# GpSimd takes the whole weighing of the values in the last body, and every engine's order is fitted again

## The edit

In the tail GpSimd weighs both halves of every tile of B1, B2 and B3, where VectorE weighed half 0: twelve operations of 128 x 1024 move. ScalarE no longer waits, before it copies a tile's q, k and v in the tail, for the first half's sum, and the signal of the weighed halves now counts both. The assumed durations are changed (TensorE's parts times 1.02 in the loop and 1.08 in the tail, GpSimd's additions 1.28 for 1.18, VectorE's multiplication 1.6 for 1.25), and so are the assumed landings of the transfers (5.6 for 4.3 us, 5.3 for 5.0, 3.8 for 3.3, 7.2 for 6.0, 4.0 for 3.2). The load of the bias (`ke`) waits for the one before it to have landed. All strings in `ORDER`, of all six sorts of bodies and all engines, are new; of them the diff shows the loop's for GpSimd and the tail's for VectorE and GpSimd.

```diff
@@ -238,6 +238,11 @@
 
 
 def parts(s):
+    slower = 1.08 if s[0] in TAIL else 1.02
+    return [(e, d * slower if e == "pe" else d) for e, d in parts_at_full_clock(s)]
+
+
+def parts_at_full_clock(s):
 
...
         return [("pe", .45), ("act", .6)] if late else [("pe", .24), ("act", .38)]
     if k == "ob" and stage in TAIL:
-        adds = [("pool", 1.18)] * (s[3] == 1) + [("dve", .62)] * (s[3] > 1)
+        adds = [("pool", 1.28)] * (s[3] == 1) + [("dve", .62)] * (s[3] > 1)
         if s[3] == NE // EG - 1:
...
@@ -301,11 +306,11 @@
     if k == "bp":
         return [("pe", 1.0), ("act", .5), ("pool", 2.4)]
     if k == "bq":
-        return [("pool", 2.85) if s[3] and stage == "B" else ("dve", 1.25), ("dve", 1.21)]
+        return [("pool", 2.85) if s[3] and stage == "B" else ("dve", 1.6), ("dve", 1.21)]
     if k == "bx":
         return [("dve", .4), ("dve", .42), ("act", .41), ("dve", .62)]
     if k == "bv":
-        return [("pool", 2.85) if s[3] or stage == "B" else ("dve", 1.25), ("dve", 1.21)] + [("dve", .3)] * s[3]
+        return [("pool", 2.85), ("dve", 1.21)] + [("dve", .3)] * s[3]
     assert k == "br"
     return [("pe", 1.2), ("dve", .69)]
...
-            (("A", "kw", (half - 1) // 4, (half - 1) % 4 // 2), 4.3)] * (s[3] % 2 == 0 and half > 0)
+            (("A", "kw", (half - 1) // 4, (half - 1) % 4 // 2), 5.6)] * (s[3] % 2 == 0 and half > 0)
...
-        return [(("A", "ss", s[2] // 2), 0), (("A", "ke", t, p // 4), 5.0)]
+        return [(("A", "ss", s[2] // 2), 0), (("A", "ke", t, p // 4), 5.3)]
     elif k == "kw":
         t, h = s[2:]
-        return [(g_step(t, 2 * h + 1), 0)] + [(("A", "ke", t - 1, h), 5.0)] * (t > 0)
+        return [(g_step(t, 2 * h + 1), 0)] + [(("A", "ke", t - 1, h), 5.3)] * (t > 0)
     elif k == "ke":
         t, h = s[2:]
-        return [(("A", "kw", t, h), 4.3)] + [(("A", "s", (t - 1) * HP + 4 * h + 3), 0)] * (t > 0)
+        n = [(("A", "kw", t, h), 5.6)] + [(("A", "s", (t - 1) * HP + 4 * h + 3), 0)] * (t > 0)
+        return n + [(("A", "ke", t - 1 + h, 1 - h), 5.3)] * (t + h > 0)
     elif k == "xl":
...
         if e >= 4:
-            return [((maker(stage, s[2], e - 4), "bc", s[2], e - 4), 3.3)]
-        return [((stage, "gt"), 6.0)]
+            return [((maker(stage, s[2], e - 4), "bc", s[2], e - 4), 3.8)]
+        return [((stage, "gt"), 7.2)]
...
-        return [(("Q", "xl"), 3.2)]
+        return [(("Q", "xl"), 4.0)]
...
-        return [(ends(x, *slot_last(s[3])), 3.3) for x in befores(s[0])]
+        return [(ends(x, *slot_last(s[3])), 3.8) for x in befores(s[0])]
...
     "loop": {
...
         "pool": (
-            "f4efaf7bcd2gh3j2ih2khj2kh3j2kh3j2bkfcf4d2f4bfcf3d2f2bfcd2gh2ihj2hkh2jhjhkhj2hkh2j2kf4"
+            "af3ef9bcdgh2ihj2hkdh2jhjhkhj2kh3jbjkfcf3dfdf3bfcf2dfdf3bfcd2ghih2j2hkh2jhjkh2jhjkh2j2kf4"
         ),
...
     "tail": {
...
         "dve": (
-            "aoaya2pzaAa2qraqaBCaDrasEaFtGuvw2bxH2bHb2Hc4q2r2HstuvdHeHw2HxHfh2gHqHrqrisjtkHlmunHhHvhw2xH2hq2hr2st"
-            "h2uvaw2xa3JIoJKaKpJ2a3K2q2r2astuvaLayw2axaza2MAqrqaBCMrstDEFuGvMwMwxb2cMcMq2r2stMuvMwbHwxcbcH2qrqrst"
-            "uvHdw2xH3IoHepHh2fHgqrqijrkHslmtnuvHh2Hw2xhHhqHrqrstHuvhwhawxa4qrqarstauvJ2aw2aKxaJ2K2a2KqrqarstuvLa"
-            "w2xaMaIyzAMBCDbEcbFMcGbM3cbM2cH2dH6h2H4h2H4J2KJ2KhK2LhNMN2MNM2NhMN2MhNM2"
+            "axoayzpaABaCaDaEaFa3qrqaGrasGtGuG2vb3c2vwcGbGcGq2rderstfguGhijvhGklvmwhnhG3qh2Gqr2h2satua4vGavwGa3qr"
+            "qrastuIaIaJvJaIvwIaHJoapJaq2rKxrstyub2LzbvcLcbABCvwDEL2FcqrqrstcuL2v2LwLdGq2rGrGstuG2vGvwGhGq2r2stuh"
+            "G3v2wGHeofgG2ijpklmh2Gnq2rh2rstuGavh2vwa2qrqarstua2vavwIa2Iaqrqarstua3J2I2v2waJ2aqrqrstuvbKbvwbcHxLb"
+            "yzcLc2ABCDELFLdL4GhG3hG7hG3hG2IJI2J2IJhKhMLM2LhMLMLhMLMLML2"
         ),
         "act": (
...
         "pool": (
-            "agaja2haka7ilhl4ilblchldel2efclilcel2heflecefle2fia3ga2ha4ia2jmhaka3n2amoin2mohmn2oin2olhl2ilcl2gblh"
-            "edcl2eflielelchfelcelflie2falha5ia3ha4iama2jkn2monmnon2mon2ol5clel2clefl3e2l3fclemcmn2onmnoefmnenenf"
-            "no2"
+            "jgaka5ha5lali2l3hl3bcdi2e2cfl2ehcelfe2fcl2e2faila2ia2lahla4i2a4ga2hjmikinmhnonmnoi2mn2on2ohcl3i2l3hl"
+            "2i2lel2elbfcdghe2fcl2e2fci2e2flahla3i2a3ha4i2a3ha2i2mjkn2momn2on2mon2ocl3el5cl4elfe2l2clfmcemn2oemn2"
+            "oefmenfnon2o"
         ),
...
         tile_halves = [(t, h) for t in range(NT) for h in range(2)]
-        b_weighed = {"B": signal("b_weighed_B", tile_halves), "T": signal("b_weighed_T", [(t, 1) for t in tiles])}
+        b_weighed = by_family("b_weighed", "BT", tile_halves)
         b_summed = by_family("b_summed", "BT", tile_halves)
...
-                     "B": signal("dve_B", list(range(1 + 3 * NT))), "T": signal("dve_T", list(range(1 + 5 * NT)))}
+                     "B": signal("dve_B", list(range(1 + 3 * NT))), "T": signal("dve_T", list(range(1 + 4 * NT)))}
...
                     elif k == "ke":
                         t, h = s[2:]
                         act.wait_ge(bias_out.sem, bias_out.at(b, (t, h)))
+                        act.wait_ge(bias_in.sem, bias_in.before(b, (t, h)))
                         act.wait_ge(probs.sem, probs.at(b if t else b - 1, (t - 1) % NT * HP + 4 * h + 3))
...
                         n = bank_of(s)
                         bt, tt = tile_before(b, s[2])
                         act.wait_ge(b_weighed[g].sem, b_weighed[g].at(bt, (tt, 1)))
-                        if g == "T":
-                            act.wait_ge(b_summed[g].sem, b_summed[g].at(bt, (tt, 0)))
                         copy(qkvb[:, :], filled_bank(n)[:, 0:3 * C]).then_inc(free[n].sem, 1)
...
                     elif k == "bv":
                         t, half = s[2:]
                         o = ato[:, t].rearrange("p (h d) -> p h d", d=DB)
-                        part -= g == "T" and half == 0
-                        if part < 0:
-                            dve.wait_ge(b_sum[g].sem, b_sum[g].at(b, t))
-                            then(weigh_v(v, half))
-                        elif part == 0:
-                            if g == "B" or half:
-                                dve.wait_ge(b_weighed[g].sem, b_weighed[g].at(b, (t, half)))
+                        if part == 0:
+                            dve.wait_ge(b_weighed[g].sem, b_weighed[g].at(b, (t, half)))
                             red(ato[:, t, half * 64:half * 64 + 64],
                                 W[:, half * 1024:half * 1024 + 1024].rearrange("p (n g) -> p n g", g=HB),
                                 ALU.add).then_inc(b_summed[g].sem, 1)
```

More of the change, by code:

```diff
@@ L266, in parts @@
     if k == "ob":
-        adds = [("pool", 1.18)] if s[3] else []
+        adds = [("pool", 1.28)] if s[3] else []
         if s[3] == NE // EG - 1:
@@ L469 @@
         "pe": (
-            "a2bac4d4e16f8gdhgdhighi2hdihgdihjihghidihghjidhgkihidighdhjighihdi2ghjhidhgkihidihghidjhgihi2ghjhihg"
-            "kihi2gh2ijhihi2jk"
+            "a2bac4d4e15fef7gdhghdihgihidghidhjighihidhigijhdhigkhihdigdhijigh2idighjhdihgkihi2dhghidjhighi2ghjhi"
+            "hgkihi2hghijhihi2jk"
         ),
         "dve": (
-            "baca2da2e2ae2a3f7gf3gf2afhfagf2a2f2gfaf3hgf2af2gf2afhfgf2a2gh"
+            "baca3dae2ae2a3f2afaf5gf2gfafaf2hgf4gf4hgf4gf2afhfagf2a2gah"
         ),
         "act": (
-            "baca3d2ad2e2fae2fgh16i8jegkjefkjkj2kejgkjefklkjkjejkgkljefkjkgej2kefklj2kjkegjkjlkefkj2kjekgkjelfkjk"
-            "jgjkjklkj2kjkjkjklkl"
+            "ba3ca2d4e2fe2fgah15ihi7gjekjefjkjkjkegjkeflkj2kjkekgj2lkefjkjkjegkefklj2kjkegjkjlkefkj2kjgek2jeflkjk"
+            "j2gkjklkj2kjk2j2klkl"
         ),
@@ L485 @@
         "pe": (
-            "klab4c2mc2d16e8fcfgcghfghghchgfgcihfgh2gchgfgihchgfjhgcgfhcghihgfghchgfgihcgfjhghchgfghcighfghfhg2ih"
-            "gfjhgh2fg2ihghgh2ij"
+            "kab4c4ld15ede7fcgfcgmhfgh2ghgcfchgighfgh2cgfigchghfjhgchfgcghihgfghchfgigchfghjhgchfgcghighfghfhg2ih"
+            "gfjhgh2gfghighgh2ij"
         ),
         "dve": (
-            "hijabklcmd2nd2ope6fe4fe2qege2fe3feqeqe2gfe5fe2gefe2fgq"
+            "hiabcd4jklmnoe2pe4feqeq2e2fe4gfe4fe3gefe5fe2gefe2fgq"
         ),
         "act": (
-            "albc4d2emfd2neg16h8fidijdeji2jijifdj2deki2jijfdijikjdejoi2jdfjidejikijfjidijikjdeji3jdfj2idkiej2i2fj"
-            "ijkjijioijijijkjoko"
+            "ablc4d2ed2fgeg14hgh2mh5idfjidejni2jijdifjdeoijkjijidifjikjdeijijfdijdejikij2fdi2jkjdeiji2jdifjijdeki"
+            "joji2fjijkji2jioj2i2jkjko"
         ),
         "pool": (
-            "bcad4"
+            "bacd4"
         ),
@@ L501 @@
         "pe": (
-            "klkmklmkl2klm2klmamk2b2lmkblbmlkmkc2lmklmlmklkc2kmd9ld4lkmdld2meme4oe3onfo2cgfhgcgfhgchpghfp2hpcgiqh"
-            "gfhrgr2gchrfhgir2crgfjhgrhchgfsrcghrihgfrghcrghfr2ighcgrfhjrghctgfhcghighfgh2fgighugfjhgh2gfgh2gigh2"
-            "ij"
+            "klkmlmk3l3kmlmam2kb2lmkbkbl2cmkclkmlkm2kl2mc2kld6kd3lmd4md2emedeklme4noeofopcgfchgoghfghphgcphfpcigq"
```

(60 more changed lines are left out.)

## The program it belongs to

```python
def _L0_attn_b_ref(x, Wq, bq, Wdown, bdown, Wup, bup, Wout, bout):
    ...
    q = apply_rope(q)
    k = apply_rope(k)
    att = jnp.einsum('bthd,btgd->bthg', q, k) / jnp.sqrt(jnp.float32(Dh))
    att = jax.nn.softmax(att, axis=-1)
    out = jnp.einsum('bthg,btgd->bthd', att, v)
    out = out.reshape(B, T, D)
    return out @ Wout + bout
...
x = L0_attn_a_X
x = x + _L0_attn_a_ref(_layernorm(x, axis=-1), ...)
x = x + _L0_ffn_ref(_layernorm(x, axis=-1), ...)
x = x + _L0_attn_b_ref(_layernorm(x, axis=-1), ...)
x = x + _L0_ffn_ref(_layernorm(x, axis=-1), ...)
return x
```

## Where the time went without the edit

| | |
|---|---|
| median of 3 runs | 3698.43 us (3691.18 to 3700.2) |
| the profiled execution's own time | 3709.31 us |
| its span in the profile | 3707.5 us |
| TensorE (PE) busy | 3310.2 us, 89% |
| VectorE (DVE) busy | 2391.3 us, 64% |
| ScalarE (ACT) busy | 2050.9 us, 55% |
| GpSimd (POOL) busy | 2023.4 us, 55% |
| mean granted TensorE clock | 0.955 |

### Its profile

One profiled execution on the slowest core, in us unless ns is written; L12 is line 12 of the kernel. 1 busy time (PEld: TensorE's weight loads), 2 busy tenths in 40 slices (PEclk: granted clock), 3 DMA queues, 4 the chain that ended last, 5 costly groups with the idle time before them and its releaser, 6 DMA issues. The chain is left out here.

```text
span 3707.5 us, 67333 instructions
## 1 busy us (share of the span) xinstructions
PE 3310.2 (89%) x18823; PEld 2015.6 (54%) x18823; DVE 2391.3 (64%) x6471; ACT 2050.9 (55%) x5273; POOL 2023.4 (55%) x1880
## 2 busy tenths in 40 slices
PE   5799998999999999999999999999998999977677
PEld 3565756564655656465565646556564655633233
DVE  2533665675657667566766756676675667798884
ACT  4576564655555565555556555555655545544345
POOL 0001354564757556475755657565565756666556
PEclk8889998999999999999999999999999999999799
DMA  6243333322424332242423324242332424221111
GB/s 163 82 146 91 118 97 97 103 87 91 127 73 132 94 104 87 90 126 76 132 89 99 95 92 126 76 132 86 102 95 88 129 77 126 84 64 46 44 48 58
DMA packets 257996, 359.02 MB, mean 97 GB/s; under 512 B 23577, under 2 KB 172442, under 8 KB 240922
## 3 DMA queue, kind: packets, MB, share of 16 engines
q10 hardware_dynamic: 176280, 209.80, 18.0%
q1 hardware_dynamic: 81282, 144.18, 13.7%
HBM read 279.47 MB, written 74.45 MB: 95 GB/s over the span
## 5 line engine op out<-in xcount | busy, mean ns | idle before, releaser
L1784 PE MATMUL bank_X<-FPT,wf 128*128 128x512 f16 x4176 | 996.2, 388 | 62.4 <-POOL FPT L1169 42.4
L1169 POOL TENSOR_TENSOR FPT<-xs,FPT 128x512 f16<-128x512 f32 x464 | 561.0, 1220 | 585.9 <-ACT FPT L1229 585.4
L1784 PEld LDWEIGHTS bank_X<-FPT,wf 128*128 128x128 f16 x4176 | 407.5, 100 | 555.1 <-issue 99.2
L1184 POOL TENSOR_TENSOR xs<-xs 128x512 f32<-128x512 f32 x324 | 417.4, 1288 | 360.4 <-DVE xs L1681 345.3
L1229 ACT ACTIVATE FPT<-xs 128x512 f16<-128x512 f32 x464 | 286.8, 626 | 545.2 <-DVE xs L1669 311.6
L1341 ACT ACTIVATE L<-L,nmx 128x256 f32<-128x256 f32 (+1 forms) x1024 | 480.2, 472 | 75.6 <-DVE nmx L1628 64.5
L1875 PE MATMUL bank_OV<-V,PT 128*128 128x64 f32 x3584 | 479.7, 277 | 37.1 <-ACT PT L1229 33.7
L1875 PEld LDWEIGHTS bank_OV<-V,PT 128*128 128x128 f32 x3584 | 466.7, 198 | 84.5 <-ACT PT L1229 41.6
L1628 DVE CUSTOM_DVE_ANT_0 L<-bank_S,E 128x256 f32<-128x256 f32 (+1 forms) x1024 | 348.7, 386 | 209.1 <-PE bank_S L1854 161.4
L1669 DVE TENSOR_TENSOR xs<-xs,bank_X 128x512 f32<-128x512 f32 x464 | 307.4, 680 | 267.6 <-DMA xs<-routing 222.6
L1229 ACT ACTIVATE PT<-bank_TP 128x512 f32<-128x512 f32 (+1 forms) x512 | 274.6, 536 | 232.4 <-PE bank_TP L1864 229.4
(11 more groups left out here) (289 smaller groups left out, 5275.8 us busy)
## 6 DMA issues: line engine op xcount, KB each, us to landing
E<-bias_scratch ACTq DMA_DIRECT2D x128, 1024.0 KB, 4.9
xs<-routing SPq DMA_DIRECT2D x464, 256.0 KB, 3.4
bias_scratch<-G ACTq DMA_DIRECT2D x128, 512.0 KB, 4.7
QT<-routing SPq DMA_DIRECT2D x48, 256.0 KB, 3.2
res_a<-in_L_attn_a_X ACTq DMA_DIRECT2D x15, 256.0 KB, 3.8
out<-res_z ACTq DMA_DIRECT2D x13, 256.0 KB, 4.4
bias_scratch<-E SPq DMA_DIRECT2D x2, 1024.0 KB, 7.4
routing<-rwT SPq DMA_DIRECT2D x29, 32.0 KB, 2.3
```

The source lines that it names most:

```text
L1169: v.tensor_tensor(out=xparts[:, e % 4, 1], in0=xs[:, e % 4], in1=xparts[:, e % 4, 0], op=ALU.subtract).then_inc(lo_pool[lane].sem, 1)
L1184: v.tensor_tensor(out=to, in0=to, in1=xs[:, part_of(t, q)], op=ALU.add).then_inc(out_adds[g]["pool"].sem, 1)
L1784: last = mm(to, w(i), xv(j), start=start and n == 0, stop=stop and n == 2)
```

## Forecast, written ahead of the run

It took TensorE to bound the kernel until the last body and VectorE in the tail. From 3698 us it took 28 for the moved weighing and 11 for the refit, 3659, and predicted 3660 us, range 3624 to 3706.

## On the chip

The kernel now needs 0.72% more time.

| | before | after |
|---|---|---|
| median of 4 runs | 3699.31 us (3691.18 to 3702.84) | 3724.49 us (3719.24 to 3726.9) |
| ratio, 95% interval | | 1.0072 [1.0055, 1.0089] |
| span of the profiled execution | 3707.5 us | 3722.8 us |
| VectorE busy | 2391.3 us | 2397.0 us |
| GpSimd busy | 2023.4 us | 2037.7 us |

The account below looks back on a forecast made before the run.

Parts of the forecast that it names:

- VectorE sets the pace of the tail: Tail, 3200 to 3600 us: VectorE, busy 338.7 of 400 us while TensorE idles 97 us, was said to set the pace.
- 28 of the 48 us: Tail: of the 48 us taken from VectorE, 28 us were counted as shorter span.
- 48 us leave VectorE: Tail: twelve weighings at a median of 4032 ns leave VectorE, 48 us of the busiest engine.
- The two weighings in a row make each tile's chain 1.6 us longer: Per-token attention in the tail: both halves serial on GpSimd, 5.6 us against 4.03, cost 19 us in all where uncovered.
- The refit gives 11 us: Steady bodies: new orders save a sixth of TensorE's 69 us of waits for low halves and copied probabilities, 11 us.
- the waits may as well move elsewhere: Steady bodies: the refit may shift TensorE's 69 us of waits to other places instead of saving 11 us.
- The way to a slower kernel that it named: Tail and loop: serial weighing costs 19 us in full, twelve bodies lose 1 us each, about 3729 us; slower had 0.11.
- The 89.47% that the prediction gives TensorE until the last body: Before the last body: TensorE bounds the kernel, busy 89.47% of the mean stretch.

## Review

### Why the prediction was wrong

The main cause: the refitted orders are worse than the old ones, in the loop and in the tail, and the move of the weighing is worth nearly nothing. With the move alone the kernel took 3700.2 us against 3701.9 (ratio 0.9994 [0.9979, 1.0009], between 8 us faster and 3 us slower); with the new orders of the start and the loop alone it was 12.4 us slower (1.0039 [1.0023, 1.0056]), with the new tail, order and move, 14.9 us slower (1.0036 [1.0019, 1.0053]), and with the tail's new order while VectorE weighed as before 18.6 us slower (1.0053 [1.0035, 1.0071]). Loop and tail together, 27 us, make the 25 us that were lost. The 12.4 us are not those of the new wait of the bias load: a loop that keeps this wait and has one operation of GpSimd moved is back at the time of before (1.0003 [0.9987, 1.0019]).

- **VectorE sets the pace of the tail (the last body), so work taken from it is time saved: the step that failed first.** VectorE was the busiest engine there, 338.7 of 400 us, and from that 28 of the 48 us taken from it were counted as time. What ends the tail is the chain of per-token attention through B1, B2 and B3, its three runs of four tiles each in the last body: in nine profiles the time from its end to the kernel's end stays between 108.5 and 113.3 us, while the time to its end runs from 355.4 to 478.9 us. The weighing is a part of this chain whichever engine does it. For the last tile the chain of work that ended last holds 4.14 us of VectorE's weighing before, and with the move alone 2.58 and 2.81 us of GpSimd's. A busy share of 85% says how much an engine has to do, not what the chain gains when a part of it changes engines.
- **48 us leave VectorE: mis-sized by more than half.** With the move alone its busy time in the tail fell by 19.5 us, from 369.5 to 350.0. The sum took twelve times the median, 4.03 us; their mean was 3.24, 38.9 us in all. And part of a 4.03 us weighing was time that VectorE stood blocked by GpSimd's own weighing, counted as busy. The shortest of the twelve took 1.95 us; the last tile's took 4.13 us, from 3581.88 to 3586.01, beside GpSimd's from 3581.40 to 3584.16, so 1.85 us of it are left behind GpSimd's end. With twice the weighing on GpSimd, other operations of VectorE stand blocked instead: the experts' multiplications grew from 1056 to 1196 ns each, and two small operations of a gate took 2.17 and 2.70 us beside two weighings and 0.23 and 0.19 us away from them.
- **The two weighings in a row make each tile's chain 1.6 us longer: wrong in sign.** The first half is summed while the second is weighed. In the last tile the time from the end of the exponentials to the last sum fell from 8.3 us (3581.2 to 3589.6) to 7.0 us with the change (3601.9 to 3608.9). Of the 8.3 us 1.2 belong to two operations of the experts between weighing and sums, so that without them the two are nearly alike. Over all twelve tiles of the tail this stretch comes to 123.1 us before and 115.4 with the move alone, 0.6 us a tile less. The whole chain with the move alone is 5.2 us shorter in the one profile that there is of it, 355.4 against 360.6; two other profiles with the old tail have 360.1 and 360.5.
- **The refit gives 11 us: wrong in sign.** The prediction said that the waits may as well move elsewhere, and they did: TensorE's wait for copied probabilities fell from 30.4 to 2.2 us, and that for GpSimd's low halves (what the 16-bit rounding of an expert's input leaves over) rose from about 58 to 84 us. (The 38.6 us that the prediction took for it left out 19.8 us of the same wait, which the profile puts down to nobody.) Most of the time that the loop lost hangs on one place: at the begin of each body GpSimd's new order puts the layer norm of per-token attention ahead of the first expert's low half. With this one operation moved the new loop took 3703.9 us against 3702.6 for before (1.0003 [0.9987, 1.0019]), where it had lost 12.4 us. How it brings the time back is open: TensorE's wait for low halves hardly fell with it, from 79.8 to 76.3 us.
- **The tail's order was left out.** No term and no rival in the prediction had a price for new orders of the tail, though all four strings of it were new. The way to a slower kernel that it named, serial weighing and a worse loop, was half right: the loop, 12 us as it said, and not the weighing. That its 3729 us lie near the measured 3724 is luck: the weighing, to which it gave 19 us, cost nothing, and the tail's order, to which it gave nothing, cost about as much.
- **What stays open.** Which parts of the tail's new order hold the chain back is not settled. With the change the second of the twelve tiles already ends 20.6 us later than before, and the last 17.7 us later, so the first tiles are where to look. Moving the gate of one router behind the second tile's sums ended that tile 8.5 us earlier, and the next tile took it all back; moving every part of the chain up by up to two places made the kernel 121 us slower than before. The clock granted to TensorE over the tail was 0.90 before and 0.87 with the change; whether that costs time or only follows from the idle time, no run separates. That the order as a whole is at fault is shown, a single place in it is not.
- **Two slips that change nothing.** The 89.47% that the prediction gives TensorE until the last body is its mean over the whole execution; and 48 less 19 is 29, not 28 us.

That VectorE and GpSimd block one another agrees with the Trainium skill, "SBUF — State Buffer", section "Who interferes with whom": it says that an operation of VectorE with two inputs in SBUF (the memory that both engines work in), or a `tensor_scalar` in a two-port mode, contends with a GpSimd operation that reads SBUF, that the later one waits for the whole of the earlier, and that a reduction doesn't contend. The trace agrees: beside two weighings of GpSimd 0.23 us became 2.17 and 0.19 us became 2.70, the latter ending at 3313.61 us, 0.05 us after the second weighing, and a sum of 128 x 1024 beside a weighing took its usual 1.22 us. No run here shows in which mode the `tensor_scalar` ran.

### What to carry to other kernels

Before work is taken off the busiest engine, ask whether that engine's busy time is its own: here a weighing that ran far over its shortest duration was waiting for the other engine, and when it was moved part of the wait went to other operations. Ask also whether the moved work leaves the chain that ends last, or only changes its engine there. Price a new static order as a risk of its own, apart from the change that it comes with, and time the two apart: here the change was neutral and its two orders cost 12 and 15 us. In a loop look first at what stands ahead of the first work of the body on each engine: here one operation of GpSimd moved there brought back 10 of the 12 us.

### What the runs showed of the hardware

- VectorE's operations of 128 x 64, 0.2 us long, took up to 2.70 us when GpSimd was weighing 128 x 1024; its sums of one input did not slow down (1.22 us).
- At the turn from one body of the loop to the next VectorE stood idle with nothing to wait for in the profile: 4.2 us with the old order and 3.7 us with the new, at the turn near 1060 us.
